# Zero matmuls in TensorE's opening, and the first keys and queries split ahead of the context, in a fused decoder block

## What was changed

A tile of zeros (a slot of `e_tiles` that the first heads write later) is set by VectorE as its first instruction. TensorE multiplies it by itself, 128 rows by 512 columns in float32, 7 times before the identity and the normalised rows are there, and 4 times between the transposes of x and the first keys. The products go to bank 4, which the context's projection starts anew. On ScalarE, the high parts of the first keys move ahead of the context weights' split, and those of the first queries ahead of the context's split. On VectorE, the low parts of both move ahead of the context's low part. TensorE's own order is otherwise the same.

```diff
+        zeros = e_tiles[:, TB, :]
@@ ScalarE
             for k in range(KB):
                 weight_high(W_Q, k)
+            keys_high(0, 6)
             act.wait_ge(cw_in, 32)
             act.activation(cw_hi, cw_raw, ACT.Copy).then_inc(cw_hi_made, 1)
+            queries_high(0, 7)
             act.wait_ge(ctx_in, 16)
             act.activation(c_hi, c_raw, ACT.Copy).then_inc(c_hi_made, 1)
-            keys_high(0, 6)
             weight_high(W_V, 0)
             weight_high(W_V, 1)
-            queries_high(0, 7)
             weight_high(W_V, 2)
             weight_high(W_V, 3)
@@ VectorE
+            dve.memset(zeros, 0.0).then_inc(zeros_set, 1)
             for a in range(2):
                 for j in (2 * a, 2 * a + 1):
                     dve.wait_ge(x_in[j], 16)
@@
                 weight_low(W_Q, k)
+            keys_low(0, 6)
+            queries_low(0, 7)
             dve.wait_ge(c_hi_made, 1)
             dve.tensor_tensor(c_lo, c_raw, c_hi.bitcast(F32), ALU.subtract).then_inc(c_lo_made, 1)
-            keys_low(0, 6)
-            queries_low(0, 7)
@@ TensorE
+            def keep_busy(n):
+
+                for _ in range(n):
+                    pe.matmul(bank[4][:, :], zeros[:, 0:P], zeros, start=True, stop=True)
+
+            pe.wait_ge(zeros_set, 1)
+            keep_busy(7)
             pe.wait_ge(ident_in_s, 16)
             for j in range(TB):
                 turn_row(j)
+            keep_busy(4)
             first_keys(6)
             queries(0, 7)
             pe.wait_ge(cw_lo_made, 1)
```

More of the change, by code:

```diff
@@ L228, in build @@
             sem(n) for n in ("gate_psum", "up_psum", "silu_made", "mid_made", "mid_hi_made", "mid_lo_made", "d_psum", "d_first", "acc_made"))
-        out_stored, table_in = sem("out_stored"), sem("table_in")
+        out_stored, table_in, zeros_set = sem("out_stored"), sem("table_in"), sem("zeros_set")
         def stacked(h):
```

## The program it belongs to

```python
x = x + attention(layernorm(x), w_qkv, w_out, b_out)          # 16 heads of 32, blocks of 128 keys
x = x + xattn(layernorm(x), ctx)                              # below
x = x + ffn(layernorm(x), Wg, Wu, Wd, low-rank parts, router) # 8 experts, 512 wide

def xattn(logits, features, Wq, bq, Wk, bk):   # features: the context, 512 x 256
    query = features @ Wq.T + bq               # 512 x 128
    key = features @ Wk.T + bk
    attention = softmax(query @ key.T)
    return logits @ attention.T
```

## Baseline

| | us |
|---|---|
| time before, median of 2 runs | 292.42 (287.74 to 297.11) |
| the profiled execution, time | 289.62 |
| its span, slowest core (core 3) | 287.8 |
| span of the 8 cores, shortest to longest | 279.9 to 287.8 |
| PE busy | 260.0 (90%) |
| VectorE / ScalarE / GpSimd busy | 172.3 / 165.1 / 143.6 |
| mean granted TensorE clock, core 3 / core 5 | 0.970 / 1.000 |

### One profiled run, no edit

One profiled execution on the slowest core, in us unless ns is written; L12 is line 12 of the kernel. 1 busy time (PEld: TensorE's weight loads), 2 busy tenths in 40 slices (PEclk: granted clock), 3 DMA queues, 4 the chain that ended last, 5 costly groups with the idle time before them and its releaser, 6 DMA issues.

```text
span 287.8 us, 4573 instructions; the slowest of 8 cores (279.9 to 287.8 us)
## 1 busy us (share of the span) xinstructions
PE 260.0 (90%) x1610; PEld 214.2 (74%) x1610; DVE 172.3 (60%) x379; ACT 165.1 (57%) x318; POOL 143.6 (50%) x101
## 2 busy tenths in 40 slices
PE   0469987989998899899999999699999999999995
PEld 0457875757764555567789999699999999999993
DVE  2848569779987965346322688757352536435342
ACT  2667776776888967633758823545554454654220
POOL 0264039673457762715675448248556456546000
PEclk9997999999997959999999999799999999999999
DMA  7974499954053222040004245285756655452001
GB/s 168 306 258 104 121 277 240 299 163 109 0 138 103 73 75 73 0 148 0 0 11 138 67 155 189 59 252 182 207 209 221 214 166 165 148 187 74 0 2 73
DMA packets 30567, 38.66 MB, mean 134 GB/s; under 512 B 2896, under 2 KB 21456, under 8 KB 30544
## 3 DMA queue, kind: packets, MB, share of 16 engines
q1 hardware_dynamic: 30544, 38.36, 44.5%
HBM read 33.11 MB, written 0.52 MB: 117 GB/s over the span
## 4 chain that ended last, share of the span: by engine, by line
PE 63%; DVE 13%; ACT 6%; POOL 6%; issue 5%; DMA 4%; SPq 2%; ACTq 0%; DVEq 0%; POOLq 0%
PE bank L1306 9%; PE bank L1311 9%; PE bank L1307 9%; PE bank L115 6%; PE bank L116 6%; PE bank L117 6%; DMA pT<-ctxT 4%; POOL e_tiles L345 4%; PE bank L1110 3%; DVE row_max L693 3%; PE bank L1083 3%; PE bank L1069 3%; PE bank L1114 3%; PE bank L1058 1%; ACT e_tiles L451 1%
## 5 line engine op out<-in xcount | busy, mean ns | idle before, releaser
L336 POOL TENSOR_TENSOR wlo<-raw,whi 128x1024 fp32r<-128x1024 f32 x34 | 82.5, 2434 | 50.5 <-ACT whi L409 50.5
L1306 PE MATMUL bank<-own_hi,whi 128*128 128x256 f32 x256 | 65.0, 286 | 2.4 <-DVE stack L975 2.4
L1307 PE MATMUL bank<-own_hi,wlo 128*128 128x256 f32 x256 | 64.8, 285 | 0.0
L345 POOL TENSOR_TENSOR e_tiles<-e_tiles,coef 128x512 f32<-128x512 f32 x32 | 32.6, 1039 | 42.2 <-DVE coef L730 42.2
L1306 PEld LDWEIGHTS bank<-own_hi,whi 128*128 128x128 f32 x256 | 49.3, 193 | 5.4 <-DVE stack L975 2.6
L409 ACT ACTIVATE whi<-raw 128x1024 fp32r<-128x1024 f32 x48 | 50.5, 1052 | 2.8 <-DMA raw<-Wg 2.8
L1307 PEld LDWEIGHTS bank<-own_hi,wlo 128*128 128x128 f32 x256 | 49.5, 194 | 1.1
L1311 PE MATMUL bank<-own_lo,whi 128*128 128x256 f32 x256 | 41.5, 285 | 0.0
L973 DVE TENSOR_TENSOR bank<-bank,pT 128x256 f32<-128x256 f32 x32 | 13.8, 431 | 41.1 <-PE bank L1311 40.6
L1311 PEld LDWEIGHTS bank<-own_lo,whi 128*128 128x128 f32 x256 | 35.7, 194 | 0.0
L652 ACT ACTIVATE stack<-bank 128x256 fp32r<-128x256 f32 x32 | 12.3, 384 | 32.1 <-DVE bank L973 32.1
(11 more groups left out here) (180 smaller groups left out, 465.7 us busy)
## 6 DMA issues: line engine op xcount, KB each, us to landing
raw<-Wg SPq DMA_DIRECT2D x16, 512.0 KB, 4.7
raw<-Wu SPq DMA_DIRECT2D x16, 512.0 KB, 6.1
raw<-Wd SPq DMA_DIRECT2D x16, 512.0 KB, 3.6
stack<-parts SPq DMA_DIRECT2D x48, 96.0 KB, 2.2
raw<-w_qkvT SPq DMA_DIRECT2D x6, 512.0 KB, 10.0
xall<-x SPq DMA_DIRECT2D x4, 256.0 KB, 4.4
raw<-w_outT SPq DMA_DIRECT2D x2, 512.0 KB, 7.0
pT<-ctxT SPq DMA_DIRECT2D x1, 512.0 KB, 12.3
```

The source lines that it names most:

```text
L336: pool.tensor_tensor(unit_part(wlo, u % 3, m), unit_part(raw, u % 2, m), unit_part(whi, u % 3, m).bitcast(F32), ALU.subtract).then_inc(lo_ ...
L345: pool.tensor_tensor(at, at, coef[:, h % 2, t, :].rearrange("p (k o) -> p k o", o=1).broadcast_to([P, TB, P]), ALU.mult)\
L1306: pe.matmul(dst, hi[:, k, :], own_hi[:, k, :], start=k == 0, stop=False)
L1307: pe.matmul(dst, lo[:, k, :], own_hi[:, k, :], start=False, stop=False)
```

## A guess before measuring

It took arrivals and splits to bound the first 30 us, with everything later following head 0's scores. On the slowest core, +0.3 for the context, -0.6 for the clock and about -0.5 for later drops took 287.8 to 287.0 us, range 283 to 293.

## Measured

The edit cost 0.74% of the run time.

| | before | after |
|---|---|---|
| executions of the first comparison, us | 287.33, 287.74, 288.38, 288.39 | 289.68 to 290.38, median 289.87 (9 runs) |
| ratio to before | | 1.0074, 95% interval 1.0057 to 1.0091 |
| profiled execution, us (span of its slowest core) | 289.62 (287.8) | 290.22 (288.4) |
| spans of the 8 cores in it, shortest, mean, longest | 279.9, 284.0, 287.8 | 281.9, 285.2, 288.4 |
| PE busy on the slowest core | 260.0 | 269.9 |

The change made the kernel slower by about 0.7%. The times in both columns leave out the executions in which one die was slowed by several per cent, which both kernels have; one of them, of 297.11 us, is in the median of 292.42 given as the time before. The profiled execution of the kernel before took 289.62 us, 1.2 us above the longest of the four; its mean span, 284.0 us, is close to that of three other executions, 284.3.

The account below looks back on a forecast made before the run.

Parts of the forecast that it names:

- the fourth, on the clock: After the opening's zeros, clock at 0.67 for 5.2 us: one chance in three that the drop goes, weighted -0.6 us.
- What bounds the opening: First 30 us: arrivals and splits bind, not TensorE's work; everything later follows head 0's scores, behind context and first values.
- What the zeros cost: Opening on TensorE: seven zeros end between 9 and 11 us; four more last 3.4, pushing first keys from 14.6 to 15.2.
- The danger that it named: Opening: zeros wholly at half clock, first keys 4 to 6 us late and the context with them, giving 293 us.
- The delay of the context: Opening, slowest core: queries' high part stands before the context's split, delaying it 0.2 to 0.4 us; +0.3 in the sum.
- The other 0.5 us: Later in the kernel: about -0.5 us for other, unforeseen shifts in later drops of the clock.

## Review

### Why the prediction was wrong

The prediction gave 287.0 us, with a range of 283 to 293 and 84% for within 2%. The measured 289.9 us lies in the range and within 2%, but on the other side of before: it forecast 0.8 us less, and the kernel became about 2 us slower. The prediction took five steps, and the fourth, on the clock, had the wrong sign.

**What bounds the opening.** It said that what counts is when the context's projection starts and at what clock it and the first values run, because the scores of head 0 stand behind them. That held. With three more multiplications of zeros in the wait for the context, the projection began as in the change (22.50 against 22.56 us), only the clock was different, and the time was 284.5 us instead of 289.9. It also said that everything later follows the scores of head 0, and that held in part only: the scores came 1.4 us earlier there, and the kernel ended 5.4 us earlier.

**What the zeros cost.** It put the end of the first seven multiplications of zeros at 9 to 11 us and the first keys at about 15.2. They ended at 9.1 to 10.6, and the keys began at 14.1 to 15.3, 14.8 on average. With the zeros and the old order of the splits the kernel took 288.2 us, 0.999 of before. The step held, and so did its remark that the half-rate first keys of core 5 would go. The danger that it named, zeros wholly at half clock and first keys 4 to 6 us late, did not come: the first keys were 0.4 us later than before on average.

**The delay of the context.** It gave 0.2 to 0.4 us, and this was mis-sized. It was worked out on one core, the slowest, where the context landed late, at 19.7; the average is 18.7, before and after. Over the 8 cores the context's split began between 17.0 and 20.1 us before (mean 18.78), and between 19.5 and 20.4 after (mean 20.03): the queries' split, which now stands ahead of it, was never ready to start before 19.2 us, and on the early cores before the context had landed by 17.0 to 18.5. The projection moved by 0.8 us on average, from 21.74 to 22.56. The queries' split is not all of it: with it put back behind the context's the projection still began at 22.10, as ScalarE and VectorE went through the keys' split first.

**The clock.** It gave one chance in three that the zeros would take the drop over 22 to 27 us away, for -0.6 us. This is the step that turned the sign: the mean granted clock of a core over the whole program did not rise, it fell, from 0.986 (24 cores in 3 executions) to 0.980 (72 in 9). The change did not keep the drop in the opening, it spread it: before, 3 of 8 cores had it, the ones that had waited 2.5 us or more for the context; after, all 8 waited 2.77 to 2.96 us and 7 had it. It is the order that makes the wait longer, 2.8 us on average with the order alone and 2.9 with the change, against 1.9 before; with the zeros alone it was 2.0, as they take away only the half-rate first keys, which had filled the wait on two cores. The length alone does not decide, though: with the zeros and the old order four cores dropped after 1.59 to 1.80 us, a wait that three cores had before without a drop, and two others, with 1.82 and 2.41 us, did not drop. What else decides was not found. The prediction said itself that the zeros do not fill this gap, but it drew only the neutral conclusion from that, since it looked at a core that had the drop already and could get no worse.

The Trainium skill, page "TensorE: Matmul & The Clock Gate", Part 1, tells that the array has two levels, 1.2 GHz when it has been idle and 2.4 GHz when it has been kept busy. The traces agree with both levels: behind the wait of 2.77 us on core 7 of the change, 512 columns of fp32r come every 0.43 us while the granted clock is down, and every 0.23 us once it is back.

**The other 0.5 us.** They were taken off for later drops of the clock, with no row behind them. They did not come: in its two profiled executions the change had 4 and 2 of 8 cores with a drop over 100 to 110 us, where the kernel before had 4, and 7 of 8 in both over 180 to 190, where it had 5.

**The main cause of the measured outcome.** The metric is the slowest of 8 cores, and in the kernel before the cores differed: on some the context came early, on some slow first keys filled the wait, and 5 of 8 had no drop of the clock behind it. The change makes all cores alike in waiting 2.8 to 3.0 us for a context whose split comes later, and TensorE's clock falls to half behind that wait on nearly all. Mean span of a core over the executions compared: 284.3 us before (3 executions), 286.0 with the change (9; 285.6 over 4 more on another chip), 281.8 with the change and the wait filled (4). That the drop of the clock behind the wait costs time is shown by the last one: nothing else was changed, no data came earlier, the mean clock was 0.997, and 5.4 us went.

How the loss divides can be estimated from the spans and clocks of single cores. Over the 24 spans before (8 cores, 3 executions) and the 72 with the change, the span is about 2.3 us longer for each 0.01 that the mean granted clock is lower. The clock fell by 0.006, which makes 1.4 of the 1.7 us between the mean spans. The other 0.3 us, the difference at equal clock (at 0.986, 284.4 us before and 284.7 with the change), is what is left for the later context. This is a fit and not an experiment. The metric is the slowest core, and more drops make a core that has most of them more likely: the lowest clock of the eight was 0.970 in all 9 executions of the change and in 1 of 3 before.

Which part of the change carries it, the times do not settle: the order of the splits without the zeros took 289.1 and 289.7 us, the zeros without the order 288.2, and the change with only the queries' split back 289.4 (0.9983 to 1.0048 of before), which is too close to call.

**What stays open.** 1.4 of the 5.4 us stand in the scores of head 0. The rest goes with later drops of the clock, near 100 to 110 us and 180 to 190 us. With the change and the wait filled, 1 and 4 of 8 cores had them; with the change 4 and 7, and in its second profiled execution 2 and 7; before 4 and 5. With the wait filled in the kernel before, 4 and 6 of 8 still had them although the opening had no drop behind the wait, and with only the queries' split put back it was 6 and 7. The counts of single executions vary, but the mean clock over four executions with the wait filled, 0.997, says that the later drops mostly went with the first. That the opening has an effect on them is likely; what it passes on over 70 us was not found.

### What to carry to other kernels

Before work is moved ahead of a wait in an in-order list, compare when each of the two becomes ready on every core, not on the slowest: data that land late on one core may be early on the others, and the moved work then chains them to its own producer. Here multiplying zeros helped only inside the wait ahead of the work that counts: eleven multiplications ahead of it left the time as it was (288.2 us against 288.6), with the moved splits it was 289.9, and three more inside the wait gave 284.5. The same three in the kernel before gave nothing (288.2 and 289.0 us), as there they pushed the projection 1.0 us back. A slow stretch that fills a wait may be free: core 5 before ran its first keys at half rate, waited 0.15 us for the context and had the shortest span. And one profiled execution is one draw: in one of the zeros alone 6 of 8 cores dropped in the opening, while 12 of 32 cores over four executions hardly dropped at all.

### What the runs showed of the hardware

The granted clock of the windows need not tell of a slow start. On core 5 of the kernel before it reads 1.00 over 14.6 to 17.5 us, and only 7 matmuls of 512 columns fall there, 0.43 us from one to the next; on core 3 they come every 0.23 us in the same stretch, with the same 1.00:

```profile
14.60:17.50 2.90, 2.90 (x7) 2.33 (x8) 1.89 (x4) 2.45 (x5) 1.88 (x2) 1.00 1.04 350
14.60:17.50 2.90, 2.90 (x13) 2.40 (x14) 1.97 (x4) 2.02 (x4) 1.88 (x2) 1.00 0.97 321
```

The rate of the matmuls themselves shows it (x7 against x13). Where it matters, read both.

The second copy of the keys on VectorE (L683, 128 x 512 float32, SBUF to SBUF) took 0.42 us on core 1 and 1.51 on core 3 of the same run, the change with only the queries' split put back behind the context's. On core 3 a GpSimd subtraction had started 0.05 us ahead of it, and on core 1 the copy started 0.03 us ahead of the subtraction, which then took 1.51 instead of 1.27 us:

```profile
19.15 1.27 POOL L361 TENSOR_TENSOR stack<-pT,stack 128x512 fp32r<-128x512 f32 x1 [0.35 <-ACT stack L534]
19.20 1.51 DVE L683 COPY parts<-parts 128x512 f32<-128x512 f32 x1
```

```profile
19.28 0.42 DVE L683 COPY parts<-parts 128x512 f32<-128x512 f32 x1
19.31 1.51 POOL L361 TENSOR_TENSOR stack<-pT,stack 128x512 fp32r<-128x512 f32 x1
```

The Trainium skill, page "SBUF — State Buffer", section "SBUF: two separate sides", says that the port pair that GpSimd shares with VectorE in its two-port modes is "an exclusive lock, not a bandwidth split", held by whichever starts first for its whole instruction. Both pairs of rows agree in kind: the late one takes longer, whichever it is, the copy by 1.09 us and the subtraction by 0.24. The copy stands on the context's chain, but a short one did not bring the context earlier here: on core 1 the next instruction of that chain, the subtraction for the context on VectorE, took 1.77 us instead of 1.21 on core 3, beside the same GpSimd instruction, and the projection began at 22.06 against 21.99:

```profile
20.14 1.77 DVE L785 TENSOR_TENSOR stack<-pT,stack 128x1024 fp32r<-128x1024 f32 x1 [0.44 <-ACT stack L536]
```
